# Prefetching two instead of three pairs of weight tiles inside the expert output stage

### Which function is being tuned?

```python
g = relu(einsum('btd,edf->btef', x, wg))          # d = 1024, f = 2048, e = 8
p = einsum('btd,edf->btef', x, wp)
all_out = einsum('btef,efd->bted', g * p, wo)     # wo is "wexp" in the kernel
expert_out = sum of the two chosen experts, weighted by the gates
```

### What does the change do?

The first half of an output stage issues the pairs for two further projection steps (0 and 1) instead of three (0, 1 and 2). The third pair is then issued by the projection stage's own call of `emit_wgp(tb, e, ft)` at `ft` = 2, which does nothing for pairs issued before. In GpSimd's order that places it after the last `wexp` tile of the second half. After the last expert of the first block it comes after the load of `wo_attn`.

```diff
                     for half in range(NHALF):
                         for f in range(16):
-                            if half == 0 and f < 3:
+                            if half == 0 and f < 2:
                                 if e + 1 < E:
                                     emit_wgp(tb, e + 1, f)
                                 elif tb + 1 < NTB:
                                     emit_wgp(tb + 1, 0, f)
                             ws = f % 8
                             ...
                             w.wait("gpsimd", "tS", prevuse)
                             w.do("gpsimd", lambda q, e_=e, f_=f, ws_=ws: q.dma_start(
                                 out=wobuf[:, ws_, :],
```

### What does the profiler show before the change?

The page is one execution under the profiler, slowest core; times in us unless marked ns, Lnnn a source line. Parts: engine busy times, 40 slices in busy tenths (PEclk is TensorE's granted clock), DMA queues, the critical chain, the costliest instruction groups (busy, mean ns, idle before and its releaser), DMA issues.

```text
span 4113.0 us, 45731 instructions; the slowest of 8 cores (4069.4 to 4113.0 us)
## 1 busy us (share of the span) xinstructions
PE 3636.0 (88%) x15210; PEld 1472.3 (36%) x15210; DVE 836.3 (20%) x1346; ACT 757.2 (18%) x1231; POOL 727.4 (18%) x1038
## 2 busy tenths in 40 slices
PE   2388989899898989788889899999898989999897
PEld 1133434344343434222222222344343434444343
DVE  2321212112121211122222222212121211112121
ACT  2320101010110101044444443010010101011010
POOL 1012222222222222100000000021222222221221
PEclk9599999999999999888888888999999999999998
DMA  3158788797969778700000000396868778796966
GB/s 62 41 52 110 65 103 80 99 96 83 108 71 112 68 103 78 107 1 0 1 1 1 1 1 1 67 104 76 108 72 108 74 101 90 93 107 73 115 67 128
DMA packets 618337, 290.79 MB, mean 71 GB/s; under 512 B 547324, under 2 KB 547357, under 8 KB 618118
## 3 DMA queue, kind: packets, MB, share of 16 engines
q0 software_dynamic: 610624, 271.03, 57.8%
q1 hardware_dynamic: 7494, 16.86, 1.2%
HBM read 550.39 MB, written 8.39 MB: 136 GB/s over the span
## 4 chain that ended last, share of the span: by engine, by line
PE 83%; DVE 5%; DMA 4%; ACT 3%; issue 3%; DVEq 0%; POOL 0%; SPq 0%; ACTq 0%; POOLq 0%
PE psum L539 22%; PE psum L547 21%; PE psum L607 21%; PE psum L770 4%; PE psum L766 4%; DMA s_areaC<-wexp 4%; DVE s_resid L629 3%; PE psum L756 3%; PE psum L760 3%; PE psum L801 1%; PE psum L658 1%; ACT s_areaB L776 1%; PE psum L340 1%; ACT s_areaB L701 1%; ACT s_areaB L708 1%
## 5 line engine op out<-in xcount | busy, mean ns | idle before, releaser
L607 PE MATMUL psum<-s_areaC,s_areaA 128*128 128x512 bf16 x4096 | 969.5, 398 | 189.9 <-DMA s_areaC<-wexp 114.1
L539 PE MATMUL psum<-s_xnT,s_wgbuf 128*128 128x512 bf16 x4096 | 970.3, 380 | 22.7 <-DVE s_resid L629 17.9
L547 PE MATMUL psum<-s_xnT,s_wpbuf 128*128 128x512 bf16 x4096 | 971.0, 380 | 0.0
L558 ACT ACTIVATE s_areaB<-psum 128x512 bf16<-128x512 f32 x512 | 305.7, 597 | 2572.0 <-PE psum L539 2568.2
L607 PEld LDWEIGHTS psum<-s_areaC,s_areaA 128*128 128x128 bf16 x4096 | 412.3, 101 | 744.5 <-issue 313.0
L503 POOL DMA_DIRECT2D s_wgbuf<-wg x256 | 224.6, 877 | 2427.2 <-PE psum L539 2355.8
L565 DVE TENSOR_TENSOR s_areaA<-s_areaB,psum 128x512 bf16<-128x512 bf16 x512 | 352.0, 688 | 1359.2 <-PE psum L547 1353.4
L539 PEld LDWEIGHTS psum<-s_xnT,s_wgbuf 128*128 128x128 bf16 x4096 | 399.6, 98 | 510.5 <-issue 37.3
L547 PEld LDWEIGHTS psum<-s_xnT,s_wpbuf 128*128 128x128 bf16 x4096 | 401.6, 98 | 486.2 <-issue 9.2
L629 DVE SCALAR_TENSOR_TENSOR s_resid<-psum,s_w_tm,s_resid 128x512 f32<-128x512 f32 x256 | 192.1, 750 | 1047.9 <-PE psum L607 1023.9
L588 POOL DMA_DIRECT2D s_areaC<-wexp x512 | 272.6, 541 | 695.5 <-PE psum L607 694.7
(11 more groups left out here) (111 smaller groups left out, 728.5 us busy)
## 6 DMA issues: line engine op xcount, KB each, us to landing
s_areaC<-wexp POOLq DMA_DIRECT2D x512, 256.0 KB, 6.4
s_wgbuf<-wg POOLq DMA_DIRECT2D x256, 256.0 KB, 4.5
s_wpbuf<-wp POOLq DMA_DIRECT2D x256, 256.0 KB, 6.1
s_areaB<-x SPq DMA_DIRECT2D x16, 512.0 KB, 3.6
y<-s_resid SPq DMA_DIRECT2D x2, 4096.0 KB, 11.8
s_areaC<-wo_attn POOLq DMA_DIRECT2D x1, 2048.0 KB, 16.8
s_wcat<-wdq POOLq DMA_DIRECT2D x1, 64.0 KB, 4.1
s_wcat<-wdkv POOLq DMA_DIRECT2D x1, 64.0 KB, 4.2
```

What stands on the lines that cost most here:

```text
L539: w.do("tensor", lambda t, c_=c, tb_=tb, tt2_=tt2, gs_=gs, b_=gb: t.matmul(bank(b_)[:, :], S["wgbuf"].ap()[:, gs_, c_, :], S["xnT"].ap()[: ...
L547: w.do("tensor", lambda t, c_=c, tb_=tb, tt2_=tt2, gs_=gs, b_=pbk: t.matmul(bank(b_)[:, :], S["wpbuf"].ap()[:, gs_, c_, :], S["xnT"].ap()[ ...
L558: w.do("scalar", lambda s, b_=gb, sl_=gp_count % 2: s.activation(out=Ebuf[:, sl_, :], in_=bank(b_)[:, :], func=AF.Relu), inc="sS")
L607: w.do("tensor", lambda t, f_=f, dh_=dh, tt_=tt, bk_=bk, ws_=ws, tb_=tb: t.matmul(bank(bk_)[:, :], hbuf[:, f_, tt_ * 128:(tt_ + 1) * 128], ...
```

### What were the times without the change?

| | before |
|---|---|
| median time | 4112.47 us (3 runs, lowest 4111.98) |
| profiled execution: time / span of the slowest core | 4114.87 / 4113.0 us |
| spans of the 8 cores | 4069.4 to 4113.0 us |
| TensorE busy, share of the span | 3636.0 us, 88% |
| VectorE / ScalarE / GpSimd busy | 836.3 / 757.2 / 727.4 us |
| lines 539, 547, 607 (projections, output) busy | 970.3 / 971.0 / 969.5 us |
| weights moved by the queue that GpSimd feeds | 271.03 MB, 57.8% of the 16 DMA engines' span |
| share of the chain that ended last: PE / DVE / DMA | 83% / 5% / 4% |
| median time from issue to landing: wexp / wg / wp | 6.4 / 4.5 / 6.1 us |

### What did the forecast say?

TensorE was taken to bound the kernel in the expert layers, apart from waits where output stages begin. 15 x 7.2 = 108 us less, minus about 0.4 us a stage: 4112 - 102 = 4010 us, range 3995 to 4062.

### Faster or slower?

New time over old: 0.9725, so faster.

The changed kernel takes 4007.98 us (median of 9 runs), the kernel before 4121.49 us in the runs taken with it (10): a ratio of 0.9725, 95% interval 0.970 to 0.975. It is faster by about 113 us; 4010 us were predicted. Some executions of both kernels ran in a slower state, with a lower granted clock on one die: they count in the medians, but not in the ratio. The profiled execution took 4002.84 us, its slowest core (core 7) 4001.0 us (before: core 0, 4113.0).

The account below looks back on a forecast made before the run.

Parts of the forecast that it names:

- The main cause: In the expert layers' output stages, moving the third pair behind the last tile cuts TensorE's wexp waits: about 102 us less.
- GpSimd's order of issue: In the output stage, GpSimd waits for a slot, issues the third pair, then tile 2, landing about 9 us later behind 512 KB.
- The late pair costs nothing: Third pair behind the stage's last tile: TensorE first has eight tiles (about 14 us) and two projection steps (about 14 us).
- 15 x 7.2 us: Fifteen of sixteen output stages each lose a 7.2 us wait for tile 2: 108 us, nearly all of 114.1 us.
- Tile 1 and the rest: In each output stage, tile 1 lands when its matmuls start; tiles still late cost about 0.4 us a stage.
- The likeliest miss: In the output stage, tiles 2 to 9 are limited by transfer rate, not order; half the wait returns: 4060 us.

### Why was the prediction right?

**The main cause.** The forecast was about 102 us less, 4010 us; 4007.98 us were measured (ratio 0.9725). The third pair of `wg` and `wp` tiles no longer stands in the transfer queue ahead of the output stage's tile 2. The queue was full, and the pair took 6.2 us of it in the mean of the fifteen output stages that prefetch for a further expert (7.8 us in the stage whose timeline was read, where TensorE stood still for 7.20 us). The waits for `wexp` on the profiled core fell from 114.1 to 36.3 us. Two runs show that it is the bytes: with the pair put back behind tile 7, where it delays no tile's issue, the kernel took 4073.27 us (0.9911 of the time before); with GpSimd held back at tile 2 until the last projection is done, but nothing transferred there, it took 4012.59 us (0.9762).

**GpSimd's order of issue.** The prediction named two things in one sentence, GpSimd's wait for a free slot and the 512 KB ahead of tile 2. Only the second accounts for the time. With GpSimd held back alone, in the stage read a wait of 5.56 us left tile 2 about 1.0 us late: the queue was still busy with the second pair and tile 1, which landed 1.7 us after tile 2's issue. An earlier issue into the full queue gained little in the sum: held back, TensorE waited 31.3 us for `wexp` in the mean of the eight cores, and 26.4 us when it was not. The Trainium skill (*Perfetto Trace Analysis*, section "DMA Instruction — SWDGE (GPSIMD)") says of a transfer issued by GpSimd that the instruction's end in the profile is the end of making the descriptors, not of moving the data. The trace agrees: the third pair's second issue took 0.87 us, and its data landed 8.8 us after the issue began.

**The late pair costs nothing.** This step of the prediction held. The pair, issued behind the stage's last tile, landed 6 us before the next projection stage began in the stage read, and no projection step of the run waited for weights.

**15 x 7.2 us.** The prediction multiplied the 7.20 us wait of the one stage it had read by the fifteen stages, and took that for nearly all of the 114.1 us. This term was too large: the longest wait was taken for the typical one. Added up over the timeline of the kernel before, the 15 waits at tile 2 make 89.1 us (3.97 to 7.20 each), and the other 14 of the 29 are waits at tile 1, 25.0 us. The stage that was read was the only one of the fifteen with no wait at tile 1. The change took the 89.1 us away, but for 0.2 us.

**Tile 1 and the rest.** The prediction had tile 1 landing in time and only 0.4 us a stage (6 us) left over. In fact TensorE waits for tile 1 in all 15 stages on the profiled core, 35.9 of the 36.3 us that are left (all waits for `wexp` make 26.4 us in the mean of the eight cores); tile 1 stands behind the second pair. With that pair also moved to the end of the stage, the waits are gone and the kernel takes 3951.96 us (0.9624).

**The clock.** The prediction left it out, and that made up for the two misses: it counted on 102 us less waiting where 77.8 us came, and TensorE's busy time gave 29.4 us that it had not counted. That the total of 4010 us came so close is luck; the mechanism is not. Behind the 7.20 us wait TensorE is granted 0.51 of its clock, the 1.2 GHz level, for 3.8 us, which hold 10 matmuls instead of 19. In the kernel before, matmuls behind the wait ran at this level in all fifteen stages, which cost 29.6 us; with the change in three stages (4.7 us); with two pairs moved to the end, and no wait for `wexp` left, in none. Line 607 took 969.5 us busy before, 946.6 with the change, and 931.0 with no wait for `wexp` at all (core 3). So each stage of the kernel before paid for its wait twice.

**The likeliest miss** named in the forecast, that tiles 2 to 9 are limited by the transfer rate, did not come: in the stage read a tile landed every 1.57 us and TensorE uses one in 1.73 us. But the margin is thin: by these two numbers the sixteen tiles of a half take about 25 of its 28 us (an estimate), and a pair of 6.2 us more does not fit.

**What the change made worse.** On core 0 the waits at tile 1 rose from 25.0 us before to 34.3 us after. Tiles 2 to 7 are now in flight behind tile 1, and they slow it down: with GpSimd held back ahead of tile 2 and nothing else altered, the waits at tile 1 fell from 30.0 to 6.2 us in the mean of four cores (1, 3, 5 and 7), while those at tile 2 rose from 0.1 to 19.9 us.

**What stays open.** How transfers in flight share the 16 engines no run shows. The run that held GpSimd back issued tile 2 about 0.8 us earlier in the stage than the kernel before did; what that remainder of the hold was worth was not measured.

### What carries over to other kernels?

Where a queue is full, ask of each prefetch what it stands in front of: place the loads in the order of their deadlines, and a load that is due later goes behind those due now, into the stretch where the queue has room. Read the waits of every stage before multiplying one: the longest is not the mean, and one line of waits can sum two kinds. Look for matmuls at half clock behind a TensorE wait, and where the trace shows them, count them with it.

### What did the runs show of the hardware?

- **The clock can fall after a short wait, and need not after a longer one.** In one stage of the changed kernel TensorE stood still for 2.22 us, and 1.1 us after its matmuls had resumed the granted clock went to the 1.2 GHz level for 3.4 us. On the same core the clock also fell in the stages with waits of 4.20 and 3.49 us, but not in the other twelve, whose waits at tile 1 were 1.15 to 3.82 us. So the length of the wait alone does not tell. Stretches of the stage with 2.22 us (same columns as above):

```profile
2677.49:2679.70 2.21, 0.00 (x0) 0.02 (x1) 0.00 (x0) 0.00 (x0) 0.53 (x1) 1.00 1.04 167
2679.70:2681.00 1.30, 1.29 (x6) 0.60 (x7) 0.00 (x0) 0.00 (x0) 0.00 (x0) 0.93 1.16 191
2681.00:2684.30 3.30, 3.30 (x9) 1.21 (x8) 0.00 (x0) 0.00 (x0) 0.53 (x1) 0.51 1.07 158
2684.30:2700.00 15.70, 15.70 (x75) 7.09 (x73) 0.00 (x0) 0.00 (x0) 4.75 (x9) 1.00 1.05 167
```

- **A `wg` or `wp` tile costs the full queue about twice as much as a `wexp` tile of the same 256 KB.** In the kernel before, the third pair took 6.2 us in the mean of fifteen stages, or 3.1 us a tile, against 1.56 us for a `wexp` tile. The pair's rows of 128 columns are 256 B each as bf16, a `wexp` row of 1024 columns 2 KB; the page counts 547,324 of 618,337 packets under 512 B. The Trainium skill (*DMA: Bandwidth & Descriptors*, section "Specifications") gives 512 B as the least transfer for full rate. The trace agrees with it in direction; no run here changed the row length.
